# Second attention of a four-layer network: the early tiles' projection, rotation and turning moved beside the late tiles' residuals and norm

## Chip, cores and metric

One core of one Trainium2 chip. The metric is the device time of one execution in microseconds (us); the number to predict is the median over several executions of the changed kernel.

## What is computed

The input is 4 sequences of 256 tokens with 256 features, 1024 tokens in all. Four layers follow each other, each on the layer norm of its input and added to it:

```python
x = x + _L0_attn_a_ref(_layernorm(x, axis=-1), ...)   # gated linear attention, 8 heads
x = x + _L0_ffn_ref(_layernorm(x, axis=-1), ...)      # w3 (sigmoid(w1 x) * (w2 x)), ternary weights, 704 hidden
x = x + _L0_attn_b_ref(_layernorm(x, axis=-1), ...)   # 16 query heads, 8 key heads of 16, rotated, block mask
x = x + _L0_ffn_ref(_layernorm(x, axis=-1), ...)      # the same feed-forward again
```

The second attention projects each token to q, k and v, rotates q and k by position, takes the softmax of the scores inside a sequence and projects the result. With two blocks per sequence all blocks are selected, and the larger of the reference's two masks is zero everywhere, so the softmax runs over all 256 keys of a sequence.

## The kernel before

Tokens lie in 8 tiles of 128 (`NT`), two per sequence (`TT`); the early half is tiles 0 to 3 (`HTT` = 4), the late half tiles 4 to 7. Every engine has one queue, written out by hand, and runs it in order; engines wait for each other through named counters (`sems[...]`). PSUM is one tensor `bank` of 8 banks. The order of the work is thus the order of the Python code in each engine's block, and nothing reorders it.

The first feed-forward layer (s = 2) goes by halves. `up(2, g)` on PE computes hidden part g % 6 of half g // 6 for both weights into two banks (0 and 1 are not among them: the even g use 4 and 5, the odd g 2 and 3); ACT takes the sigmoid (L843), DVE multiplies (`hidden`, L1200), ACT makes the high half-precision part (`high`, L849) and DVE the low one (`low`, L1208). `up(2, g)` waits until `hidden` of g - 2 has freed its banks. `down(2, t)` projects tile t back (12 matmuls, L535) into bank 6 or 7; it waits for all parts of its half (`hl_in2`) and, from tile 2 on, until the residual of tile t - 2 has been taken out (`res_in2`). DVE adds the residual (L1213). While the late half of `up` runs, DVE makes the norm of the early tiles for the second attention in small steps between its other work (`norm_steps(3, 0, ...)`, the last of them the four normalised tiles `xn`, L988). The norm of the late tiles comes behind their residuals, in one piece: statistics per tile (L1314), their aggregation (L1317), Ln and Exp on ACT (L902, L904), one Newton round of three small operations (L234 to L236) and four `xn` tiles (L1324).

The second attention starts on PE with `turn(3, 0, ...)`: 8 transposes (L345) of the early `xn` tiles into two banks; ACT copies the two banks to `xnT` (`turned`, L718). `qkv(t)` projects a tile (L570) from `xnT`; ACT copies q and k (L882) and v (L886) out; POOL makes the products with cosine and sine (one operation L1417, two L1420); DVE adds them (`rotate`, two operations, L1266) into `rot`; PE turns the result (`turn_qk`, L582 and L586); ACT copies q and k, turned, to `qT` and `kT` (L891, L894). Then `row_pair(p)` computes scores of a pair of heads (L614, small matmuls with 32 rows of input) and DVE takes their row maxima (`row_max`, L1276). 24 of the 32 row pairs are interleaved with the tiles: tile t's turn of the loop holds the row pairs of tile t - 2, four each, `turn_qk(t)` and `qkv(t + 2)` between them. The maxima are needed before the softmax loop (`scores`, `values`, `project_o`) that follows. The first two row pairs write banks 0 to 3.

Ahead of this loop the queues hold, before the change: on PE `turn(3, 0, 0)`, `down` of the tiles 4 to 7, `qkv(0)`, `qkv(1)`, `turn(3, 1, 6)`; on ACT a table load (L898), the copy of the turned early half, the copies of `qkv(0)`, Ln and Exp of the late norm, the copies of `qkv(1)`, the copy of the turned late half; on DVE the late residuals with their statistics, the norm, the four `xn` tiles, `rotate(0)` and `rotate(1)`; on POOL the products of tile 0, 1, 2 and so on as soon as the copies are there. SP's queue plays no part here: all weights were loaded in the first tenth of the run.

## Time and profile before

| | us |
|---|---|
| median of 3 runs | 373.52 (372.40, 373.52, 377.49) |
| the profiled execution | 374.67 |
| its span, first to last instruction | 372.9 |
| mean granted TensorE clock | 0.959 |
| end of the last but one `up` of the early layer to start of row pair 2 | 195.86 to 230.37 |

The busy shares and rows further down are those of the profiled execution. Its span leaves 1.8 us around it, and its time is 1.15 us above the median.

In the rows, PE is the matrix engine and PEld its weight load, DVE the vector engine, ACT the scalar engine, POOL GpSimd. An item names the line of the kernel, the operation, what it writes `<-` reads, and how many instructions are merged (`xN`). Matmuls overlap by some 0.1 us, so a merged row is a little longer than the time it takes from its neighbours.

### The profile page before, as it was taken

The numbers are of one execution on the slowest core, as the hardware profiler recorded it, in microseconds if no ns is written. First come the engines' busy times: TensorE is split into PE (matmuls) and PEld (weight loads), VectorE is DVE, ScalarE is ACT, GpSimd is POOL, SyncE is SP. The second block draws the span as 40 slices with busy tenths as digits, with TensorE's granted clock in tenths as the row PEclk, the third lists the DMA queues.
The fourth block names the chain that finished last, engine by engine and source line by source line (L and its number), as shares of the span: only waits on it lengthen the run. The fifth ranks groups of instructions, "written<-read, shape, count | busy, mean of one in ns | idle before, by whom it ended". The sixth has DMA issues, their size and how long they took to land.

```text
span 372.9 us, 9079 instructions
## 1 busy us (share of the span) xinstructions
PE 320.6 (86%) x3810; PEld 204.0 (55%) x3810; DVE 253.8 (68%) x598; ACT 175.0 (47%) x324; POOL 37.3 (10%) x55
## 2 busy tenths in 40 slices
PE   1899999999999889794997777887889999796997
PEld 1376979688797769441644344545543332342454
DVE  6942877778766977679685536888758428449372
ACT  1348955658575553753145123121266467525260
POOL 3000301101010000200000317222000000000000
PEclk9999999999999999998798969999699999989899
DMA  7970000000000000000000000000000000000002
GB/s 226 317 274 0 4 4 3 4 2 4 2 4 2 4 2 4 3 2 0 0 3 0 0 0 3 0 4 2 2 2 3 1 3 0 2 0 0 28 3 84
DMA packets 7136, 9.28 MB, mean 25 GB/s; under 512 B 1220, under 2 KB 5956, under 8 KB 7096
## 3 DMA queue, kind: packets, MB, share of 16 engines
q1 hardware_dynamic: 7096, 8.70, 7.1%
q8 instruction: 30, 0.49, 0.5%
q14 instruction: 10, 0.08, 0.1%
HBM read 7.59 MB, written 1.05 MB: 23 GB/s over the span
## 4 chain that ended last, share of the span: by engine, by line
PE 58%; DVE 25%; ACT 10%; issue 4%; DMA 1%; SPq 0%; POOL 0%; DVEq 0%; ACTq 0%
PE bank L400 10%; PE bank L535 7%; PE bank L523 6%; PE bank L614 6%; DVE nmx L1276 5%; PE bank L633 4%; PE bank L645 4%; PE bank L570 4%; DVE scratch L1200 2%; DVE region L1208 2%; PE bank L657 2%; PE bank L425 2%; PE bank L391 2%; PE bank L491 2%; PE bank L345 2%
## 5 line engine op out<-in xcount | busy, mean ns | idle before, releaser
L1276 DVE TENSOR_REDUCE nmx<-bank 128x4 f32<-128x1024 f32 x32 | 37.8, 1209 | 13.5 <-PE bank L614 13.4
L523 PE MATMUL bank<-xnT,W 128*128 128x512 f16 (+1 forms) x192 | 44.0, 383 | 2.0 <-DVE scratch L1200 1.8
L918 ACT ACTIVATE scratch<-bank 128x512 f32<-128x512 f32 x64 | 33.5, 600 | 22.6 <-PE bank L633 22.6
L614 PE MATMUL bank<-region 32*128 32x256 f32 x256 | 31.2, 430 | 8.3 <-DVE nmx L1276 8.1
L535 PE MATMUL bank<-W,region 128*128 128x256 f16 x192 | 29.8, 310 | 5.6 <-DVE region L1208 5.4
L400 PE MATMUL bank<-xnT,Wq 128*128 128x128 f32 x256 | 32.0, 279 | 2.0 <-DVE scratch L1148 1.9
L523 PEld LDWEIGHTS bank<-xnT,W 128*128 128x128 f16 (+1 forms) x192 | 18.4, 100 | 27.1 <-issue 9.3
L400 PE MATMUL bank<-xnT,Wk 128*128 128x128 f32 x256 | 32.6, 283 | 0.7 <-ACT scratch L825 0.7
L400 PEld LDWEIGHTS bank<-xnT,Wk 128*128 128x128 f32 x256 | 31.5, 199 | 3.1 <-ACT scratch L825 1.8
L614 PEld LDWEIGHTS bank<-region 32*128 32x128 f32 x256 | 19.7, 199 | 23.5 <-DVE nmx L1276 20.1
L400 PEld LDWEIGHTS bank<-xnT,Wq 128*128 128x128 f32 x256 | 30.1, 192 | 4.0 <-DVE scratch L1148 3.4
L843 ACT ACTIVATE scratch<-bank 128x512 f32<-128x512 f32 (+1 forms) x24 | 14.3, 595 | 35.0 <-PE bank L523 33.9
L535 PEld LDWEIGHTS bank<-W,region 128*128 128x128 f16 x192 | 18.2, 108 | 17.1 <-issue 11.3
L633 PE MATMUL bank<-region 32*128 32x512 f32 x128 | 25.5, 639 | 0.0
L1200 DVE SCALAR_TENSOR_TENSOR scratch<-bank,scratch 128x512 f32<-128x512 f32 (+1 forms) x24 | 16.5, 688 | 10.5 <-ACT scratch L843 10.3
L345 PE MATMUL bank<-cf,xn 128*128 128x128 f32 x64 | 10.7, 309 | 13.2 <-DVE xn L988 10.2
L645 PE MATMUL bank<-scratch,vo 128*32 128x512 f32 x128 | 17.8, 636 | 3.8 <-DVE scratch L1293 3.1
L1394 POOL TENSOR_TENSOR y<-vgS,cs 128x256 f32<-128x256 f32 x8 | 4.9, 617 | 138.8 <-DVE cs L1187 138.8
L891 ACT ACTIVATE region<-bank 128x512 f32<-128x512 f32 x8 | 4.8, 598 | 28.2 <-PE bank L582 28.2
L345 PEld LDWEIGHTS bank<-cf,xn 128*128 128x128 f32 x64 | 7.8, 155 | 17.4 <-issue 15.5
L1213 DVE SCALAR_TENSOR_TENSOR Xe<-bank,Xo 128x256 f32<-128x256 f32 x16 | 6.8, 422 | 15.1 <-PE bank L535 15.0
L849 ACT ACTIVATE region<-scratch 128x512 f16<-128x512 f32 (+1 forms) x24 | 14.9, 622 | 3.6 <-DVE scratch L1200 3.6
(151 smaller groups left out, 550.5 us busy)
## 6 DMA issues: line engine op xcount, KB each, us to landing
Wk<-in_wk SPq DMA_DIRECT2D x1, 1024.0 KB, 6.6
Wq<-in_wq SPq DMA_DIRECT2D x1, 1024.0 KB, 7.4
out<-Xe SPq DMA_DIRECT2D x8, 128.0 KB, 1.7
region<-in_w1t SPq DMA_DIRECT2D x1, 704.0 KB, 8.2
region<-in_w2t SPq DMA_DIRECT2D x1, 704.0 KB, 9.3
region<-in_w3t SPq DMA_DIRECT2D x1, 640.0 KB, 9.8
Xe<-in_x SPq DMA_DIRECT2D x4, 128.0 KB, 2.1
Xe<-in_x SPq DMA_DIRECT2D x1, 512.0 KB, 3.7
```

What stands on the lines that cost most here:

```text
L345: last = nc.tensor.transpose(bank[:, b0 + k, t * P:(t + 1) * P], xn[:, c * HTT + t, k * P:(k + 1) * P], ident)
L400: last = nc.tensor.matmul(bank[:, 4 + hb, (h % HH) * P:(h % HH + 1) * P], w[:, k, h * DK:(h + 1) * DK], xnT[:, k, t * P:(t + 1) * P], star ...
L523: last = nc.tensor.matmul(bank[0:r, up_bank(g) + j, :], w[:, k, m * P:m * P + r], xp[:, k, c * HT:(c + 1) * HT], start=(k == 0 and part == ...
L535: last = nc.tensor.matmul(bank[:, 6 + t % 2, 0:D], hp[0:r, m, t * P:(t + 1) * P], W3[0:r, m, :], start=(m == 0 and part == 0), stop=(m == ...
L570: last = nc.tensor.matmul(bank[:, 4 + t % 2, :], xnT[:, k, t * P:(t + 1) * P], Wqkv[:, k, :], start=(k == 0), stop=(k == KC - 1))
L614: last = nc.tensor.matmul(bank[:, b0 + j % 2, i * T:(i + 1) * T], qT[rows, 2 * half + i, k0 + qt * P:k0 + (qt + 1) * P], kT[rows, half, k0 ...
L633: nc.tensor.matmul(dst, kT[rows, half, k0 + kt * P:k0 + (kt + 1) * P], qT[rows, 2 * half:2 * half + 2, k0:k0 + T], start=True, stop=True). ...
L645: last = nc.tensor.matmul(bank[j * VT:(j + 1) * VT, 7, :], vo[:, b * TT + kt, 2 * j + hw, :], prob[:, (GROUP * w + 2 * kt + j // 2) % SLOT ...
L849: nc.scalar.activation(hTh[0:r, m, c * HT:(c + 1) * HT], hf[0:r, g % 2, :], ACT.Copy).then_inc(sems[f"hh_in{s}"], 1)
L918: nc.scalar.activation(prob[:, u % SLOTS, i, :], bank[:, SCORE_BANKS[s % RING], :], ACT.Exp, scale=HD ** -0.5).then_inc(sems["prob_in"], 1)
L1200: nc.vector.scalar_tensor_tensor(out=hf[0:r, g % 2, :], in0=bank[0:r, up_bank(g) + 1, :], scalar=HS / XS, in1=sg[0:r, g % 2, :], op0=ALU.m ...
L1276: nc.vector.tensor_reduce(to[:, 2 * pair:2 * pair + 2, half, :], bank[:, b0:b0 + 2, :].rearrange("p j (i k) -> p j i k", i=2), AX_X, ALU.m ...
```

## The change

The early half of the second attention gets its own room and its own place in the queues. `xaT` is the storage of `Wk`, which the first attention no longer needs, so that the turned tokens need not wait for the last readers of `xnT`. PE turns the early half ahead of the last `up` (g = 11), and ACT copies it ahead of that `up`'s sigmoid. `qkv(0)` and `qkv(1)` stand ahead of the four late `down` tiles; they wait for `hidden` of g = 10 only. On DVE `rotate(0)` stands ahead of the late residuals and `rotate(1)` between them. `turn_qk(0)` waits for the last residual, as it writes the banks 6 and 7 that `down` used. The turn of the late half moves behind `qkv(3)`, to the banks 2 and 3, and the second row pair waits for its copy. The copied q and k move from part 3 of the scratch tensor, which the hidden layer still uses, to part 8.

```diff
--- before.py
+++ after.py
@@ -117,6 +117,7 @@
         resg = Xo[0:GS + 3, NT // 2:, :].rearrange("p t d -> p (t d)")
         xn = sb("xn", [P, NT, D])
         xnT = sb("xnT", [P, KC, NTOK])
+        xaT = Wk
         xh = xnT[:, 0, :].bitcast(F16).rearrange("p (k t) -> p k t", k=KC)
         xl = xnT[:, 1, :].bitcast(F16).rearrange("p (k t) -> p k t", k=KC)
         st6 = sb("st6", [P, NT, 6])
@@ -142,7 +143,7 @@
         hf = scratch[:, 3, :].rearrange("p (s t) -> p s t", s=2)
 
         rot = scratch[:, 0:2, 0:RT * P]
-        qk, ra, rb = (scratch[:, j, 0:2 * QK].rearrange("p (a h d) -> p a h d", a=2, d=HD) for j in (3, 4, 5))
+        qk, ra, rb = (scratch[:, j, 0:2 * QK].rearrange("p (a h d) -> p a h d", a=2, d=HD) for j in (8, 4, 5))
         oq = scratch[:, 8, 0:512]
         oS = scratch[:, 8, 512:512 + T]
         oT = scratch[:, 9, :].rearrange("p (a k q) -> p a k q", a=2, k=KC)
@@ -557,6 +558,8 @@
             down(2, 2)
             down(2, 3)
             for g in range(FT, UPS):
+                if g == UPS - 1:
+                    turn(3, 0, 0, "xT3_ps")
                 up(2, g)
 
 
@@ -565,9 +568,9 @@
                 if t >= 2:
                     pe.wait_ge(sems["v_in"], t - 1)
                 else:
-                    pe.wait_ge(sems["hid_in2"], UPS)
+                    pe.wait_ge(sems["hid_in2"], UPS - 1)
                 for k in range(KC):
-                    last = nc.tensor.matmul(bank[:, 4 + t % 2, :], xnT[:, k, t * P:(t + 1) * P], Wqkv[:, k, :],
+                    last = nc.tensor.matmul(bank[:, 4 + t % 2, :], xaT[:, k, t * P:(t + 1) * P], Wqkv[:, k, :],
                                             start=(k == 0), stop=(k == KC - 1))
                 last.then_inc(sems["qkv_ps"], 1)
 
@@ -577,7 +580,7 @@
                     pe.wait_ge(sems["qT_in"], t)
                     pe.wait_ge(sems["kT_in"], t)
                 else:
-                    pe.wait_ge(sems["xT3_in"], 2 * KC)
+                    pe.wait_ge(sems["res_in2"], NT)
                 for r in range(QB):
                     last = nc.tensor.transpose(bank[:, 6, r * P:(r + 1) * P],
                                                rot[:, t % 2, r * P:(r + 1) * P], ident)
@@ -592,7 +595,7 @@
                 at = SLOTTED.index((kind, i))
                 if at < 2:
                     pe.wait_ge(sems["hid_in2"], UPS)
-                    pe.wait_ge(sems["xT3_in"], KC)
+                    pe.wait_ge(sems["xT3_in"], KC * (at + 1))
                 elif at < PAIRS_EARLY:
                     pe.wait_ge(sems["max_in"], at - 1)
                 elif SLOTTED[at - 1][0] == "row":
@@ -659,17 +662,14 @@
                                                 start=(k == 0), stop=(k == KC - 1))
                 last.then_inc(sems["bo_ps"], 1)
 
-            turn(3, 0, 0, "xT3_ps")
-            down(2, 4)
-            down(2, 5)
-            down(2, 6)
-            down(2, 7)
             pe.wait_ge(w_att, 112)
             qkv(0)
             qkv(1)
-            pe.wait_ge(sems["res_in2"], NT)
-            turn(3, 1, 6, "xT3_ps")
+            for t in range(HTT, NT):
+                down(2, t)
             for t in range(NT):
+                if t == TT:
+                    turn(3, 1, 2, "xT3_ps")
                 rows = pairs_at(t)
                 for p in rows[0:2]:
                     row_pair(p)
@@ -712,10 +712,10 @@
 
         @block.scalar
         def _(act):
-            def turned(ps, done, c, b0):
+            def turned(ps, done, c, b0, to):
                 act.wait_ge(sems[ps], c + 1)
                 for k in range(KC):
-                    nc.scalar.activation(xnT[:, k, c * HT:(c + 1) * HT], bank[:, b0 + k, :],
+                    nc.scalar.activation(to[:, k, c * HT:(c + 1) * HT], bank[:, b0 + k, :],
                                          ACT.Copy).then_inc(sems[done], 1)
 
             def turned_low(i):
@@ -773,7 +773,7 @@
 
 
             act.preload_act_table_set("natural_log_exp_and_others")
-            turned("xnT_ps", "xnT_in", 0, 4)
+            turned("xnT_ps", "xnT_in", 0, 4, xnT)
             act.wait_ge(padded, 3)
             turned_low(0)
             magnitude(0)
@@ -817,7 +817,7 @@
                 last.then_inc(sems["vbd_in"], 1)
                 nc.scalar.activation(vgS[:, :], bank[:, 6, :], ACT.Copy).then_inc(sems["vg_in"], 1)
                 if n == 0:
-                    turned("xnT_ps", "xnT_in", 1, 2)
+                    turned("xnT_ps", "xnT_in", 1, 2, xnT)
                 if n:
                     root_y(n - 1)
                 for hb in range(2):
@@ -868,6 +868,8 @@
             high(2, 5)
             part_high(2, 1)
             for g in range(FT, UPS):
+                if g == UPS - 1:
+                    turned("xT3_ps", "xT3_in", 0, 0, xaT)
                 sigmoid(2, g)
                 if g > FT:
                     high(2, g - 1)
@@ -896,15 +898,15 @@
                                      ACT.Copy).then_inc(sems["kT_in"], 1)
 
             act.preload_act_table_set("natural_log_exp_and_others")
-            turned("xT3_ps", "xT3_in", 0, 0)
             qkv_in(0)
+            qkv_in(1)
             act.wait_ge(sems["agg_in3"], 1)
             nc.scalar.activation(na[:, :], mv[:, HTT:, 1], ACT.Ln, bias=eps[:, :]).then_inc(sems["lv_in3"], 1)
             act.wait_ge(sems["lv_in3"], 1)
             nc.scalar.activation(ny[:, :], na[:, :], ACT.Exp, scale=-0.5).then_inc(sems["root_in3"], 1)
-            qkv_in(1)
-            turned("xT3_ps", "xT3_in", 1, 6)
             for t in range(NT):
+                if t == TT:
+                    turned("xT3_ps", "xT3_in", 1, 2, xaT)
                 turned_qk(t)
                 if t + 2 < NT:
                     qkv_in(t + 2)
@@ -1308,7 +1310,10 @@
                                             ALU.add).then_inc(sems["res_in3"], 1)
 
 
+            rotate(0)
             for t in range(HTT, NT):
+                if t == HTT + 2:
+                    rotate(1)
                 residual(2, t)
                 dve.wait_ge(sems["res_in2"], t + 1)
                 nc.vector.bn_stats(st6[:, t, :], X[2][:, t, :]).then_inc(sems["stat_in3"], 1)
@@ -1323,12 +1328,11 @@
             for t in range(HTT, NT):
                 nc.vector.tensor_scalar(xn[:, t, :], X[2][:, t, :], mv[:, t, 0:1], ny[:, t - HTT:t - HTT + 1],
                                         ALU.subtract, ALU.mult).then_inc(sems["xn_in3"], 1)
-            rotate(0)
             for t in range(NT):
                 rows = pairs_at(t)
                 for p in rows[0:2]:
                     row_max(p)
-                if t + 1 < NT:
+                if 0 < t < NT - 1:
                     rotate(t + 1)
                 for p in rows[2:]:
                     row_max(p)
```

PE's queue before, from the first `down` tiles of the early half to the loop (L345 turns of normalised tiles, L523 `up`, L535 `down`, L570 `qkv`, L582 and L586 turns of q and k, L614 row pairs):

```order
L345 MATMUL bank<-cf,xn 128x128 x8
L535 MATMUL bank<-W,region 128x256 x24
L523 MATMUL bank<-xnT,W 128x512 x40
L523 MATMUL bank<-xnT,W 64x512 x8
L345 MATMUL bank<-cf,xn 128x128 x8
L535 MATMUL bank<-W,region 128x256 x48
L570 MATMUL bank<-Wqkv,xnT 128x512 x4
L345 MATMUL bank<-cf,xn 128x128 x8
L582 MATMUL bank<-cf,scratch 128x128 x4
L586 MATMUL bank<-cf,scratch 128x128 x2
L570 MATMUL bank<-Wqkv,xnT 128x512 x2
```

The same place now (L346, L524, L536, L573, L585 and L589 are the same lines, moved by the edit):

```order
L346 MATMUL bank<-cf,xn 128x128 x8
L536 MATMUL bank<-W,region 128x256 x24
L524 MATMUL bank<-xnT,W 128x512 x40
L346 MATMUL bank<-cf,xn 128x128 x8
L524 MATMUL bank<-xnT,W 64x512 x8
L573 MATMUL bank<-Wqkv,Wk 128x512 x4
L536 MATMUL bank<-W,region 128x256 x48
L585 MATMUL bank<-cf,scratch 128x128 x4
L589 MATMUL bank<-cf,scratch 128x128 x2
L573 MATMUL bank<-Wqkv,Wk 128x512 x2
```

The turn of the early half stands before the last `up` and the first two projections before the 48 matmuls of `down`; the turn of the late half has left this place.

DVE's queue before, from the last low part of the hidden layer on (L1208 `low`, L1213 residual, L1314 statistics, L1317 aggregation):

```order
L1208 TENSOR_TENSOR region<-scratch,region 64x512
L1213 SCALAR_TENSOR_TENSOR Xe<-bank,Xo 128x256
L1314 BN_STATS st<-Xe 128x6
L1213 SCALAR_TENSOR_TENSOR Xe<-bank,Xo 128x256
L1314 BN_STATS st<-Xe 128x6
L1213 SCALAR_TENSOR_TENSOR Xe<-bank,Xo 128x256
```

DVE's queue now (L1210, L1215, L1319 are those lines, L1268 is the rotation, two rows for one tile):

```order
L1210 TENSOR_TENSOR region<-scratch,region 64x512
L1268 TENSOR_TENSOR scratch<-scratch 128x4x4x16
L1268 TENSOR_TENSOR scratch<-scratch 128x4x2x16
L1215 SCALAR_TENSOR_TENSOR Xe<-bank,Xo 128x256
L1319 BN_STATS st<-Xe 128x6
L1215 SCALAR_TENSOR_TENSOR Xe<-bank,Xo 128x256
L1319 BN_STATS st<-Xe 128x6
L1268 TENSOR_TENSOR scratch<-scratch 128x4x4x16
L1268 TENSOR_TENSOR scratch<-scratch 128x4x2x16
L1215 SCALAR_TENSOR_TENSOR Xe<-bank,Xo 128x256
```

The rotation of tile 0 stands ahead of the residual of tile 4, that of tile 1 ahead of the residual of tile 6.

## Rows read from the trace of the kernel before

**Rows 1.** The page: busy time, share of the span, instructions.

```profile
PE 320.6 (86%) x3810; PEld 204.0 (55%) x3810; DVE 253.8 (68%) x598; ACT 175.0 (47%) x324; POOL 37.3 (10%) x55
```

**Rows 2.** Windows: length; busy PE, PEld, DVE, ACT, POOL; clock; DMA share, GB/s.

```profile
199.31:201.07 1.76, 0.01 (x2) 0.01 (x1) 1.60 (x3) 1.51 (x3) 0.00 (x0) 1.00 0.00 0
201.07:208.74 7.67, 7.67 (x49) 4.68 (x49) 2.56 (x6) 1.61 (x3) 0.00 (x0) 0.78 0.00 0
...
212.37:214.95 2.58, 0.00 (x1) 0.03 (x1) 2.51 (x4) 0.66 (x2) 2.50 (x4) 1.00 0.00 0
...
218.61:225.64 7.03, 7.03 (x20) 3.77 (x20) 0.00 (x0) 2.30 (x6) 1.64 (x3) 0.69 0.01 2
```

**Rows 3.** Chain of waits where the loop begins: start, length, what.

```profile
226.30 1.44 DVE scratch L1266 x2
...
227.78 0.66 PE bank L582 x4
...
230.37 1.09 PE bank L614 x16
```

**Rows 4.** Timeline of PE: start, length, engine, line; in brackets idle before.

```profile
183.68 3.10 PE L535 MATMUL bank<-W,region 128*128 128x256 f16 x24
...
196.40 1.89 PE L523 MATMUL bank<-xnT,W 128*64 128x512 f16 x8 [0.54 <-DVE scratch L1200]
...
198.22 1.09 PE L345 MATMUL bank<-cf,xn 128*128 128x128 f32 x8
...
208.67 3.70 PE L570 MATMUL bank<-Wqkv,xnT 128*128 128x512 f32 x8
```

**Rows 5.** Timeline of ACT and POOL.

```profile
200.31 1.28 ACT L898 ACT_TABLE_LOAD   x1
...
210.69 0.49 ACT L882 ACTIVATE scratch<-bank 128x384 f32<-128x384 f32 x1 [8.00 <-PE bank L570]
...
211.24 0.30 ACT L902 ACTIVATE na<-mv,eps 128x4 f32<-128x4 f32 x1
...
212.28 1.31 POOL L1420 TENSOR_TENSOR scratch<-scratch,cf 128x192 f32<-128x192 f32 x2
...
217.38 1.09 ACT L718 ACTIVATE xnT<-bank 128x512 f32<-128x512 f32 x2 [4.31 <-PE bank L345]
...
219.73 0.60 ACT L891 ACTIVATE region<-bank 128x512 f32<-128x512 f32 x1 [1.27 <-PE bank L582]
...
220.22 0.38 ACT L894 ACTIVATE region<-bank 128x256 f32<-128x256 f32 x1
...
226.38 1.20 POOL L1417 TENSOR_TENSOR scratch<-scratch,cf 128x384 f32<-128x384 f32 x1
```

**Rows 6.** Timeline of DVE.

```profile
190.68 0.16 DVE L978 TENSOR_TENSOR na<-ny 128x4 f32<-128x4 f32 x1
...
194.93 0.73 DVE L988 TENSOR_SCALAR xn<-Xe,mv,ny 128x256 f32<-128x256 f32 x2
...
208.78 0.42 DVE L1213 SCALAR_TENSOR_TENSOR Xe<-bank,Xo 128x256 f32<-128x256 f32 x1 [0.63 <-PE bank L535]
...
209.70 0.38 DVE L1317 BATCH_NORM_AGGREGATE mv<-st 128x2 f32<-128x6 f32 x4
...
211.87 0.47 DVE L234 TENSOR_TENSOR na<-ny 128x4 f32<-128x4 f32 x1 [1.59 <-ACT ny L904]
...
213.64 2.86 DVE L1324 TENSOR_SCALAR xn<-Xe,mv,ny 128x256 f32<-128x256 f32 x4
...
216.42 1.15 DVE L1266 TENSOR_TENSOR scratch<-scratch 128x256 f32<-128x256 f32 x4
```

**Rows 7.** Windows further on in the loop; columns as in rows 2.

```profile
251.74:257.15 5.41, 4.11 (x39) 2.75 (x38) 4.28 (x9) 0.66 (x2) 2.26 (x3) 1.00 0.00 0
257.15:260.57 3.42, 2.72 (x20) 1.61 (x20) 3.39 (x6) 0.87 (x2) 0.00 (x0) 1.00 0.02 5
260.57:267.39 6.82, 6.82 (x40) 4.98 (x40) 4.39 (x8) 0.87 (x2) 0.00 (x0) 0.50 0.01 2
```

## Prediction

> **What bounds the kernel now.** I read the page first: PE is busy for 86% of the span, DVE for 68% [rows 1]. An average over a kernel of several stages prices nothing, so I went on to the stage that the diff touches, from the end of the first feed-forward layer's `up` to the loop over token tiles of the second attention, and cut it into windows at the places where PE stops or restarts [rows 2]. The reader is to see four things there. From 199.31 to 201.07 PE is idle: it has turned the early half of the normalised tokens and waits for the last low part of the hidden layer. From 201.07 to 208.74 the four late `down` tiles run with a granted clock of 0.78. From 212.37 to 214.95 PE is idle again, while DVE is busy 2.51 us and POOL 2.50 us of 2.58: this is the norm of the late tiles, side by side with the rotation products. Then PE turns the late half, and from 218.61 to 225.64 it is busy throughout, turning q and k of tiles 0 and 1 and projecting tiles 2 and 3, at a mean clock of 0.69, that is partly at 1.2 GHz.
>
> The chain of waits [rows 3] shows where the stage hands over to the loop: rotation of tile 2 at 226.30, its turns at 227.78, the scores of row pairs 2 and 3 at 230.37. From there each tile repeats the same pattern of turns, projection, row pairs and row maxima. So I price the change by one number: how much earlier than 230.37 row pair 2 starts. Everything behind it hangs on PE, DVE and ACT.
>
> **The work is the same; its order changes.** No instruction is added or removed. With durations at full clock, PE has to do this after `up(10)` ends at 195.86 [rows 4]: 8 turns of the early half, 1.09; `up(11)`, 1.89; `qkv(0)` and `qkv(1)`, 3.70; the four `down` tiles, twice 3.10 (24 matmuls took 3.10); three groups of turns of q and k plus a projection, 2.59 each (227.78 to 230.37) [rows 3]; 8 turns of the late half, 1.09; row pairs 0 and 1, 1.09 as the 16 matmuls at 230.37 took. Sum 1.09 + 1.89 + 3.70 + 6.20 + 7.77 + 1.09 + 1.09 = 22.8 us. Before took 230.37 - 195.86 = 34.5 us for it, so 11.7 us are waits and half clock. The question is how much of them stays.
>
> **The new order, step by step** (on the clock of the trace of before, each engine in its new queue order). The last two early `xn` tiles are ready at 195.66 [rows 6], just before `up(10)` ends, so the turns moved ahead of `up(11)` find their input: 195.86 to 196.9. `up(11)` ends at 198.8 instead of 198.3, which puts the hidden layer's last part 0.5 us later. The 1.76 us in which PE waited for it are now filled by `qkv(0)` and `qkv(1)`. Their input is the ACT copy of the turned half (two instructions, 1.09 us [rows 5]), done at 198.1, in the room of `Wk`, which nothing reads any more; they end at 202.4. The last low part is there at 201.6, so `down(4)` and `down(5)` follow without a gap, to 205.5. I take full clock, since the pause that stood ahead of the fall to 0.78 [rows 2] is gone.
>
> Here the change adds a wait. DVE runs its queue in order, and `rotate(0)` now stands ahead of `residual(4)`; behind it are all four residuals, and `down(6)` waits for `residual(4)` to free its bank. ACT copies q and k of tile 0 only after the high part of `up(11)` and the table load, which ended at 201.59 [rows 5] and now at 202.1. From the start of this copy to the end of POOL's three products before took 213.59 - 210.69 = 2.90 us [rows 5]: the products are there at 205.0. `rotate(0)` beside POOL's products of the next tile took 1.44 us for two instructions [rows 3]; four of them alone took 1.15 [rows 6], so 0.6 for two. I take 1.44, since POOL goes on with tile 1 at once: `rotate(0)` ends at 206.45, `residual(4)` (0.42 [rows 6]) at 206.9. PE waits from 205.5 to 206.9, 1.4 us (0.6 if the rotation is not slowed). `rotate(1)`, ahead of `residual(6)`, has its input at most 2.9 us after tile 0's, at 207.9, and is through by 209.0 while `down(6)` and `down(7)` run to 210.0; a delay under 0.5 us would not show.
>
> `residual(7)` ends at 210.5 and lets PE turn q and k of tile 0: 0.5 us of waiting. From the residual to the aggregated statistics before took 210.08 - 208.78 = 1.30 [rows 6], so 211.35. Before, the Ln on ACT started 1.16 us later than they were there (211.24), as ACT stood at the copy of `qkv(0)`; both copies now lie ahead, long done, so Ln runs at once, and Newton starts 0.63 later (211.24 to 211.87) [rows 5, 6], at 212.05. Beside POOL one Newton step took 0.47 and the four `xn` tiles 2.86; alone the same step took 0.16 and two tiles 0.73 [rows 6]. POOL is idle until tile 2's copy, so I take the short ones: `xn` is done at 214.1.
>
> PE meanwhile: turns of tile 0 and `qkv(2)`, to 213.1; ACT's copies of the turned q and k take 0.87 together (219.73 to 220.60) [rows 5], done at 212.85; turns of tile 1 and `qkv(3)`, to 215.7; turns of the late half to 216.75; `row_pair(0)` to 217.3. `row_pair(1)` waits for the ACT copies of the late half, now in banks 2 and 3 (1.09 [rows 5]): 218.0 to 218.6, a wait of 0.7 us. Tile 2's products are ready at 216.05 (213.15 + 2.90) and its rotation at 217.5 at the latest, ahead of PE. The turns of tile 2 start at 218.6 where before had 227.78, and `row_pair(2)`, 2.59 later, at 221.2 instead of 230.37: 9.2 us earlier. The other sum: 22.8 + 0.5 (`residual(7)`) + 1.4 + 0.7 = 25.4 against 34.5 gives 9.1. I take off 0.1 for hand-overs that before has no row for: **9.0 us**.
>
> **Shared ports.** Before shows DVE slowed next to POOL: 0.72 us for an `xn` tile against 0.37, and 0.72 against 0.29 for an instruction of the rotation [rows 3, 6]. The Trainium skill, "SBUF — State Buffer", section "SBUF: two separate sides", states that the port pair which DVE shares with GpSimd is an exclusive lock, held for a whole instruction. It speaks against this change at one place: tile 1's first product (1.20 us [rows 5]) runs beside `residual(4)`. If the lock holds the residual up by all of it, the gain is 7.8; if the residual, which reads PSUM, does not take the lock, it stays at 9.
>
> **Rivals.**
> 1. *TensorE falls to half clock in the new order.* For: from 215.7 to 219.5 PE does only turns and small 32-row score matmuls. Before, the clock fell at 260.57, after a window in which PE was busy 2.72 of 3.42 us with just these two, and stayed at 0.50 for 6.8 us [rows 7]. Against: from 251.74 to 257.15 the same two ran at full clock. Half clock over 6.8 us costs at most 3.4; PE waits 1.3 of 5.4 us in such a stretch [rows 7], which can take up part, so 2.1 to 3.4, and I take 2.3. Gain 6.7: **366.8 us**. The Trainium skill, "TensorE: Matmul & The Clock Gate", section "Part 4: PE-mode transpose", says that turns do not count as busy as matmuls do. By that rule this fall is likelier than the bare rows make it, at the same price.
> 2. *POOL and DVE run into each other.* `residual(4)` is held up by a product (1.2), or tile 2's rotation comes after PE is ready for it (its margin is 1.1). Gain 7.8: **365.7 us**.
> 3. *The wait on the rotation eats the gain; slower than before.* Place: `rotate(0)` at the head of DVE's queue. Every microsecond by which POOL's products of tile 0 come after 205.0 moves `down(6)` and all behind it by one. It turns slower at 9.0 us, if they come at 214.0; slower by 2% at 221.5. Against: they took 2.9 us before, and their input precedes `down` in the new order. **376 us** if they came 11.5 us late.
> 4. *Clock dips elsewhere fall in other places when all behind moves.* The one over the late `down` tiles cost 7.67 - 6.20 = 1.5 us [rows 2, 4]; one more or one less widens the range and is no case of its own.
>
> **How the numbers follow.** The profiled execution took 374.67 us around its span of 372.9; the three runs shown have a median of 373.52, 1.15 less, and the forecast goes by it: 373.5 - 9.0 = 364.5 us (a profiled one 365.7). Chances: the forecast 0.60, rival 1 0.25, rival 2 0.12, rival 3 0.03. Low end: the rotation not slowed, 0.8, and one dip fewer, 1.5: 362.2. High end: rival 1 and a dip: 368.3. Two per cent, about what a measurement of this kernel can tell from no change, are 7.5 us, so the border is 366.05: nine tenths of the forecast's chance lie below it, a third of rival 1's and over half of rival 2's, 0.54 + 0.08 + 0.07 = 0.69 faster; slower 0.03; within 0.28.
>
> **What would show it.** Right: no idle PE between `up(11)` and the end of `down(5)`; clock 1.0 over the four `down` tiles; a wait of 1 to 1.5 us before `down(6)`, released by the residual; Newton steps at 0.16 and `xn` at 0.37 each; the turns of tile 2 near 218.6 and row pair 2 near 221.2; the same distance from row pair 2 to the end as before. Wrong: a clock of 0.5 anywhere between 200 and 222, `rotate(0)` ending after 208, or row pair 2 at 221 with a total gain under 7, which would mean that the loop or the tail gives it back.

## Result and the profile after

| | before | after |
|---|---|---|
| median on the same chip | 373.26 us | 368.34 us |
| ratio (see below), 95% interval | | 0.9742 [0.9686, 0.9798] |
| the profiled execution (span) | 374.67 (372.9) | 364.10 (362.3) |
| end of `up(10)` to start of row pair 2 (195.86 to 230.30; 194.42 to 219.61) | 34.44 | 25.19 |
| from there to the end of the span | 142.6 | 142.7 |

The changed kernel is faster. Its four executions took 364.10, 364.51, 372.17 and 372.32 us with a mean granted clock of 0.972, 0.972, 0.945 and 0.945, so its median, 4.9 us under that of before, lies between two groups. The medians here and below are over all executions; the ratios leave out those that are over 1.5% longer than the fastest of the same kernel, and so speak of the first group alone, whose 364.3 us are 9.0 under before. Of the second group no execution was profiled.

The two profiled executions differ by 10.57 us: 9.25 in the stretch of the change, and 1.44 ahead of it (`up(10)` ends at 194.42 instead of 195.86), where both kernels have the same code and queues.

The windows of the changed kernel (columns as in [rows 2]) stand for the stretch of the change and for three stretches behind it, the first of which is shown once more in part (224.26 to 228.48):

```profile
194.28:219.68 25.40, 23.04 (x131) 13.51 (x129) 16.31 (x37) 11.62 (x26) 9.68 (x12) 1.00 0.00 1
219.68:252.00 32.32, 26.41 (x187) 15.64 (x188) 25.94 (x42) 6.12 (x16) 9.01 (x12) 0.95 0.01 2
...
224.26:228.48 4.22, 4.22 (x13) 2.03 (x11) 2.62 (x4) 0.87 (x2) 0.00 (x0) 0.60 0.00 0
...
252.00:258.60 6.60, 6.60 (x38) 4.38 (x36) 4.07 (x8) 0.87 (x2) 0.00 (x0) 0.50 0.01 2
258.60:362.30 103.70, 91.19 (x560) 40.70 (x556) 61.60 (x146) 50.62 (x93) 0.00 (x0) 0.98 0.03 11
```

In the stretch of the change PE is busy 23.04 of 25.40 us at full clock. The falls of the clock over `down` and over the turns of tile 0 [rows 2] are gone. Behind it the clock falls at 252.00 for 6.60 us, as before had a fall of 6.8 [rows 7], a little earlier now. There is also a new one, from about 224 to 228 us: the projection there takes 3.27 us instead of 1.88, and this round of the loop 8.87 us instead of the 7.18 of before, whose clock was 1.00 from row pair 2 (230.30) to 260 us. Near its end the kernel before has a fall in its turn:

```profile
345.00:350.00 5.00, 4.26 (x22) 2.54 (x22) 2.26 (x4) 1.01 (x2) 0.00 (x0) 0.66 0.03 10
```

The changed kernel runs at 1.00 from 335 to 345 us, where this place has moved to. The equal distances from row pair 2 to the end (142.6 and 142.7) are thus the sum of one fall more and one fall less.

The timeline of PE, from the turns of the early half to row pair 2 (start, duration, engine, line, operation, count, and the idle time ahead with what ended it):

```profile
194.25 1.04 PE L346 MATMUL bank<-cf,xn 128*128 128x128 f32 x8
195.22 1.91 PE L524 MATMUL bank<-xnT,W 128*64 128x512 f16 x8
197.06 3.70 PE L573 MATMUL bank<-Wqkv,Wk 128*128 128x512 f32 x8
200.60 3.10 PE L536 MATMUL bank<-W,region 128*128 128x256 f16 x24
205.29 3.09 PE L536 MATMUL bank<-W,region 128*128 128x256 f16 x24 [1.59 <-DVE Xe L1215]
208.99 0.63 PE L585 MATMUL bank<-cf,scratch 128*128 128x128 f32 x4 [0.61 <-DVE Xe L1215]
...
213.77 1.04 PE L346 MATMUL bank<-cf,xn 128*128 128x128 f32 x8
214.74 1.13 PE L617 MATMUL bank<-region 32*128 32x256 f32 x8
216.03 1.13 PE L617 MATMUL bank<-region 32*128 32x256 f32 x8 [0.16 <-issue]
...
219.61 1.16 PE L617 MATMUL bank<-region 32*128 32x256 f32 x16
```

`qkv(0)` and `qkv(1)` (L573) now fill the pause ahead of `down` [rows 2]. PE stops three times: 1.59 us before `down(6)`, 0.61 before the turns of tile 0, 0.16 between the first two row pairs. The late norm no longer stops it: its turns (213.77) follow tile 1's projection without a gap.

The timeline of DVE and, below it, of ACT and POOL over the same time tells where the 1.59 us come from:

```profile
203.39 1.42 DVE L1268 TENSOR_TENSOR scratch<-scratch 128x256 f32<-128x256 f32 x2 [3.53 <-POOL scratch L1424]
204.74 0.41 DVE L1215 SCALAR_TENSOR_TENSOR Xe<-bank,Xo 128x256 f32<-128x256 f32 x1
205.18 0.43 DVE L1319 BATCH_NORM_STATS2 st<-Xe 128x6 f32<-128x256 f32 x1
...
206.31 0.61 DVE L1268 TENSOR_TENSOR scratch<-scratch 128x256 f32<-128x256 f32 x2
...
210.40 0.16 DVE L235 TENSOR_TENSOR na<-ny 128x4 f32<-128x4 f32 x1 [0.47 <-ACT ny L906]
...
210.99 1.38 DVE L1329 TENSOR_SCALAR xn<-Xe,mv,ny 128x256 f32<-128x256 f32 x4
```

```profile
199.16 1.28 ACT L900 ACT_TABLE_LOAD   x1
200.45 0.49 ACT L884 ACTIVATE scratch<-bank 128x384 f32<-128x384 f32 x1
```

```profile
202.04 1.32 POOL L1424 TENSOR_TENSOR scratch<-scratch,cf 128x192 f32<-128x192 f32 x2
203.43 1.23 POOL L1421 TENSOR_TENSOR scratch<-scratch,cf 128x384 f32<-128x384 f32 x1
204.63 1.36 POOL L1424 TENSOR_TENSOR scratch<-scratch,cf 128x192 f32<-128x192 f32 x2
```

Read it backwards from PE's wait: `down(6)` starts at 205.29, behind `residual(4)` (204.74); this stood in DVE's queue behind `rotate(0)` (203.39), which waited for POOL's last product (203.36), whose chain starts at ACT's copy of q and k (200.45), right behind the table load (199.16). DVE was idle for 3.53 us, the last of them with `residual(4)` ready behind the rotation: `down(4)` and `down(5)` ran from 200.60 to 203.7. Beside POOL's product at 204.63 the residual took 0.41 and the statistics 0.43, as they do alone, while the rotation beside the product at 203.43 took 0.71 an instruction and the one at 206.31, with POOL idle, 0.31. Newton's step took 0.16 and an `xn` tile 0.35 where before had 0.47 and 0.72 [rows 6].

### The profile page after: what moved, and what is told of

The parts are those of the page before. It is cut to its first block, busy times and chain, and to the rows that moved or that the text cites. A ratio compares the mean times of both kernels' runs of the same rounds, so it can differ in the third digit from the quotient of the medians.

```text
span 362.3 us, 9078 instructions
## 1 busy us (share of the span) xinstructions
PE 315.7 (87%) x3810; PEld 201.7 (56%) x3810; DVE 251.9 (70%) x598; ACT 174.7 (48%) x324; POOL 37.5 (10%) x55
## 4 chain that ended last, share of the span: by engine, by line
PE 59%; DVE 24%; ACT 10%; issue 4%; DMA 1%; POOL 0%; SPq 0%; DVEq 0%; ACTq 0%; POOLq 0%
PE bank L401 10%; PE bank L524 8%; PE bank L617 7%; PE bank L536 6%; DVE nmx L1278 5%; PE bank L636 4%; PE bank L648 4%; PE bank L573 3%; PE bank L660 2%; DVE scratch L1202 2%; DVE region L1210 2%; PE bank L426 2%; PE bank L492 2%; PE bank L346 2%; PE bank L392 2%
## 5 line engine op out<-in xcount | busy, mean ns | idle before, releaser
L524 PE MATMUL bank<-xnT,W 128*128 128x512 f16 (+1 forms) x192 | 44.4, 385 | 1.5 <-DVE scratch L1202 1.3
L617 PE MATMUL bank<-region 32*128 32x256 f32 x256 | 32.3, 426 | 8.3 <-DVE nmx L1278 8.0
L524 PEld LDWEIGHTS bank<-xnT,W 128*128 128x128 f16 (+1 forms) x192 | 18.5, 101 | 26.4 <-issue 8.9
L401 PE MATMUL bank<-xnT,Wk 128*128 128x128 f32 x256 | 31.8, 278 | 0.7 <-ACT scratch L825 0.7
L401 PEld LDWEIGHTS bank<-xnT,Wk 128*128 128x128 f32 x256 | 30.6, 194 | 3.1 <-ACT scratch L825 1.8
L536 PE MATMUL bank<-W,region 128*128 128x256 f16 x192 | 26.4, 285 | 5.2 <-DVE region L1210 3.4
L536 PEld LDWEIGHTS bank<-W,region 128*128 128x128 f16 x192 | 17.0, 100 | 15.3 <-issue 12.7
L346 PE MATMUL bank<-cf,xn 128*128 128x128 f32 x64 | 9.8, 297 | 10.2 <-DVE xn L990 10.2
L755 ACT ACTIVATE ysq<-yb 128x256 f32<-128x256 f32 x8 | 3.3, 415 | 28.4 <-DVE yb L1028 28.4
L1210 DVE TENSOR_TENSOR region<-scratch,region 128x512 f16<-128x512 f32 (+1 forms) x24 | 16.3, 681 | 0.3
```

The costliest lines, as they stand in the source:

```text
L346: last = nc.tensor.transpose(bank[:, b0 + k, t * P:(t + 1) * P], xn[:, c * HTT + t, k * P:(k + 1) * P], ident)
L401: last = nc.tensor.matmul(bank[:, 4 + hb, (h % HH) * P:(h % HH + 1) * P], w[:, k, h * DK:(h + 1) * DK], xnT[:, k, t * P:(t + 1) * P], star ...
L524: last = nc.tensor.matmul(bank[0:r, up_bank(g) + j, :], w[:, k, m * P:m * P + r], xp[:, k, c * HT:(c + 1) * HT], start=(k == 0 and part == ...
L536: last = nc.tensor.matmul(bank[:, 6 + t % 2, 0:D], hp[0:r, m, t * P:(t + 1) * P], W3[0:r, m, :], start=(m == 0 and part == 0), stop=(m == ...
L617: last = nc.tensor.matmul(bank[:, b0 + j % 2, i * T:(i + 1) * T], qT[rows, 2 * half + i, k0 + qt * P:k0 + (qt + 1) * P], kT[rows, half, k0 ...
L1210: nc.vector.tensor_tensor(hTl[0:r, m, tok], hf[0:r, g % 2, :], hTh[0:r, m, tok], ALU.subtract).then_inc(sems[f"hl_in{s}"], 1)
```

## Experiments

Twelve runs were made in three groups, each beside the kernel before on the same chip (its medians: 374.81, 373.38 and 374.66 us): the first four below, from the repeat to the rotations behind the late `xn`; then `down` ahead of `qkv` and the three with four fills; then the last four. "The stretch" is always the time from the end of `up(10)` to the start of row pair 2: 34.44 before, 25.19 after.

### The changed kernel again

> The changed kernel once more, timed in five rounds. My theory: its gain of 9 us is made between the end of up(10) and row pair 2 (25.4 us there instead of 34.5) and nothing is given back behind it, so most executions lie near 364 us, 2.5% under before, and the mean clock is 0.97. Rival: two of its four first executions took 372 us at a mean clock of 0.945; if the new order itself brings TensorE to half clock now and then, such executions come back here in a share of about a half, and before shows none.

Measured: 368.89 us, ratio 0.9737 [0.9670, 0.9805]; stretch 25.20. The six executions: 364.66, 365.30, 365.64 at a mean clock of 0.967 to 0.972, and 372.14, 372.34, 373.50 at 0.945. With the first four, five of ten near 365 and five near 372. Of the 33 executions of the kernel before beside the three groups, 25 had a mean clock of 0.954 to 0.959 and took 372.25 to 375.7 us, and 8 had 0.937 to 0.946 and took 377.4 to 380.4. The same code runs at two levels of the mean clock in both kernels, but in the changed one the lower level came in half of the executions instead of a quarter; with ten and 33 of them this difference can be chance. In the profiled execution (365.64 us) the clock falls once more near the end than in the first (0.57 from 337 to 341 us), and from row pair 2 to the end it takes 144.3 us instead of 142.7.

### The wait before `down(6)`: rotation behind the residuals

```diff
-            rotate(0)
             for t in range(HTT, NT):
-                if t == HTT + 2:
-                    rotate(1)
                 residual(2, t)
...
+                if t == HTT + 1:
+                    rotate(0)
...
+            rotate(1)
             dve.wait_ge(sems["root_in3"], 1)
```

> Changed kernel, but on DVE rotate(0) stands behind the residual and statistics of tile 5 and rotate(1) behind the aggregation, so that no residual waits for POOL. Theory (the wait of PE before down(6), 1.59 us in the trace of after, is on the path): that wait goes to 0, the stretch from up(10) to row pair 2 goes from 25.4 to 23.8 us and the time falls by 1.6 us. Rival (the late norm or ACT's copies end last there anyway): PE waits elsewhere instead, the stretch stays at 25 us or more, time as after within 0.5.

The timeline of PE, from `down(4)` to the turns of tile 0:

```profile
201.46 6.13 PE L536 MATMUL bank<-W,region 128*128 128x256 f16 x48
208.20 0.63 PE L585 MATMUL bank<-cf,scratch 128*128 128x128 f32 x4 [0.61 <-DVE Xe L1215]
```

The four `down` tiles run as one block of 48 matmuls, no wait within. Stretch 23.54, 1.65 less than the changed kernel, where 1.59 was the wait. With the rotations behind the residuals the wait is gone, so it hung on their place in the queue. But the executions took 363.20, 371.48, 372.60, 372.72, 375.33 and 381.42 us: only one is at the upper level of the clock (0.972), 1.5 to 2.4 us under the three of the changed kernel there (364.66 to 365.64), and the median shows no gain. The windows around the start of the softmax loop of the profiled one (372.60, mean clock 0.940) show where it lost most:

```profile
245.00:252.00 7.00, 5.33 (x38) 3.37 (x38) 6.89 (x12) 0.87 (x2) 1.54 (x3) 1.00 0.01 2
252.00:273.80 21.80, 21.00 (x101) 11.21 (x102) 11.09 (x16) 6.21 (x13) 0.00 (x0) 0.53 0.01 2
```

The clock stays at about half for 21.8 us where the changed kernel's profiled execution had 6.6. The fall ahead of it is longer too (0.52 over the 7 us from 222), and from row pair 2 to the end it took 152.0 us instead of 142.7. Ahead of the long fall PE was busy 5.33 of 7.00 us, with turns, projection and 32-row score matmuls; in the changed kernel it was 6.00 of the 7.00 us ahead of 252.

### The same wait from ACT's side: table load behind the copies

```diff
-            act.preload_act_table_set("natural_log_exp_and_others")
             qkv_in(0)
             qkv_in(1)
+            act.preload_act_table_set("natural_log_exp_and_others")
```

> Changed kernel, but ACT loads its table behind the copies of qkv(0) and qkv(1) instead of ahead of them, so the copies start 1.28 us earlier. Theory: POOL's products and with them rotate(0) and residual(4) come 1.28 us earlier, the wait before down(6) shrinks from 1.59 to 0.3 us, stretch 24.1 us, time 1.3 us under after. Rival (it is the turn of down(5) or the port shared with POOL that holds residual(4)): the wait stays over 1 us and the time stays.

Timeline of PE, the second pair of `down` tiles, and in the second fence the window of the long fall:

```profile
205.66 3.09 PE L536 MATMUL bank<-W,region 128*128 128x256 f16 x24 [0.23 <-DVE Xe L1215]
```

```profile
257.70:277.50 19.80, 19.05 (x90) 10.08 (x92) 9.73 (x14) 6.19 (x12) 0.00 (x0) 0.50 0.01 2
```

The wait shrank from 1.59 to 0.23 and the stretch from 25.19 to 23.83, by the 1.3 us of the load. Times: 363.55, 372.75, 373.18, 375.30; the profiled one (375.30) has the long fall too. So the rotation comes late because of the ACT queue ahead of it, and both cures are worth what they promised inside the stretch. In the whole each has one execution at the upper level of the clock (363.20 and 363.55 us), which agrees, and nothing certain.

### What the rotation's new place is worth: rotations back behind the late `xn`

```diff
-            rotate(0)
             for t in range(HTT, NT):
-                if t == HTT + 2:
-                    rotate(1)
                 residual(2, t)
...
                                         ALU.subtract, ALU.mult).then_inc(sems["xn_in3"], 1)
+            rotate(0)
+            rotate(1)
```

> Changed kernel with the PE and ACT order kept, but rotate(0) and rotate(1) back at their old place behind the four late xn tiles. Theory: PE does not wait before down(6), but the turns of tile 0 wait for the norm: they start 2.9 us later than in after (near 211.9 on its clock), stretch 28.3 us, time 2.9 us over after: 6 of the 9 us come from the PE order alone. Rival (the gain lies mainly in the clock that stays up and the norm freed from POOL): within 1 us of after.

Timeline of PE:

```profile
201.08 6.13 PE L536 MATMUL bank<-W,region 128*128 128x256 f16 x48
211.78 1.12 PE L585 MATMUL bank<-cf,scratch 128*128 128x128 f32 x4 [4.57 <-DVE scratch L1268]
...
213.12 2.87 PE L573 MATMUL bank<-Wqkv,Wk 128*128 128x512 f32 x4
```

370.54 us, ratio 0.9883 [0.9815, 0.9951]; stretch 29.15. Of the 9.25 us that the change wins in the stretch, 5.3 are there without moving the rotations, and 4.0 hang on them: PE stands for 4.57 us instead of 1.59 + 0.61, and after this pause runs at half clock for 3.4 us, so that the turns of tile 0 take 1.12 instead of 0.63 and the projection 2.87 instead of 1.88. I expected 28.3 and had not counted this fall. The whole time lies 5.2 us over the upper three executions of the changed kernel on this chip (365.30).

### What `qkv` in the pause is worth: `down` ahead of it

On top of the last one:

```diff
-            qkv(0)
-            qkv(1)
             for t in range(HTT, NT):
                 down(2, t)
+            qkv(0)
+            qkv(1)
```

> e4_rot_old with the four late down tiles ahead of qkv(0) and qkv(1) again; of the change only the early turn ahead of up(11), the late turn behind qkv(3) and the new room are left. Theory: PE stands idle again for 2.3 us ahead of down(4) (1.76 in before plus 0.5 for up(11)), the clock falls as before over the down tiles, the Ln waits for the copy of qkv(1), and the rotation products run beside the norm again. Stretch from up(10) to row pair 2 about 33 us, time 3 to 4 us over e4_rot_old and within 1.5 us of before. Rival (what counts is the late turn, now hidden behind tiles 0 and 1, not the projections ahead of down): stretch at most 30 us.

```profile
201.39 7.66 PE L536 MATMUL bank<-W,region 128*128 128x256 f16 x48 [2.83 <-issue]
208.98 3.70 PE L573 MATMUL bank<-Wqkv,Wk 128*128 128x512 f32 x8
217.94 1.11 PE L585 MATMUL bank<-cf,scratch 128*128 128x128 f32 x4 [5.25 <-DVE scratch L1268]
...
219.27 3.62 PE L573 MATMUL bank<-Wqkv,Wk 128*128 128x512 f32 x4
```

381.52 us, ratio 1.0209 [1.0159, 1.0259]: slower than before, by 1.6 to 2.6%. The pause of 2.83 us ahead of `down` is back, and with it the slow `down` block (7.66 instead of 6.13 for 48 matmuls), as in [rows 2]; a second pause of 5.25 us is followed by another half-clock piece. Stretch 35.27, 6.1 more than with `qkv` first. Behind it the kernel takes 148.9 us instead of 142.7, with this window:

```profile
264.50:284.70 20.20, 19.45 (x92) 10.06 (x90) 9.44 (x13) 6.19 (x12) 0.00 (x0) 0.50 0.01 2
```

All four executions had a mean clock of 0.933 to 0.937. I had expected the time of before within 1.5 us; the 35.27 would have allowed it, the long fall did not.

### Filling PE's waits, in the kernel before and in the changed one

In the loop over tiles PE waits 1.3 us per tile for the row maxima [rows 7]. From tile 2 on, four matmuls of 128x512 whose result nobody reads go there, into a bank that is free. The reference does not ask for them.

```diff
                 for p in rows[2:]:
                     row_pair(p)
+                if t >= TT:
+                    pe.wait_ge(sems["v_in"], min(t + 2, NT))
+                    for _ in range(4):
+                        nc.tensor.matmul(bank[:, 4 + (t + 1) % 2, :], W1[:, 0, 0:P], W2[:, 0, 0:512],
+                                         start=True, stop=True)
```

> Kernel before with 4 extra dense fp16 matmuls (128 rows, 512 columns, results thrown away) behind the last row pair of each tile from tile 2 on, where PE waits 1.3 us for the row maxima. Theory: they fit into that wait (4 x 0.22 us), the loop's period stays 7.2 us, and the clock does not fall between row pair 2 and the softmax loop (in before it stood at 0.50 from 260.6 to 267.4). Time 2 to 3 us under before. Rival: the fall there does not come from what PE runs in the loop, and stays; then the time is before's or up to 1 us more.

> Changed kernel with the same 4 extra matmuls per tile. Theory: clock 1.0 from up(10) to the softmax loop, the falls at 224 and 252 of the trace of after are gone, and so are the executions of 372 us; time 361 us, and 9.2 us under e6_before_fill, with the stretch still 25.2 us: the change's gain taken without clock falls behind it. Rival (part of the 10 us between before and after is the luck of where the clock falls): the distance to e6_before_fill is under 7 us.

> e2_rot_behind with the same 4 extra matmuls per tile. Theory: the wait ahead of down(6) is gone and no clock fall hides it: 1.6 us under e7_after_fill, about 359.5 us. Rival: the wait saved is handed back by a wait of the same size in the loop: equal to e7_after_fill within 0.5.

| kernel | executions, us | ratio [95%] | stretch | behind it |
|---|---|---|---|---|
| before + fills | 367.39, 367.95, 368.71, 373.95 | 0.9845 [0.9789, 0.9902] | 32.34 | 139.1 |
| after + fills | 361.20 to 364.83 (6) | 0.9712 [0.9664, 0.9759] | 25.19 | 140.6 |
| rotations behind + fills | 361.47 to 363.88 (6) | 0.9701 [0.9660, 0.9742] | 23.55 | 140.7 |

Timeline of PE in the changed kernel with fills (L684), one period of the loop, and below it the windows of that kernel:

```profile
220.98 1.16 PE L617 MATMUL bank<-region 32*128 32x256 f32 x16
222.07 1.04 PE L684 MATMUL bank<-W 128*128 128x512 f16 x4
223.44 2.26 PE L617 MATMUL bank<-region 32*128 32x256 f32 x16 [0.33 <-DVE nmx L1283]
...
228.16 1.16 PE L617 MATMUL bank<-region 32*128 32x256 f32 x16
```

```profile
182.00:220.98 38.98, 36.42 (x203) 20.39 (x200) 26.69 (x71) 16.66 (x35) 9.65 (x12) 1.00 0.00 1
220.98:332.00 111.02, 101.61 (x657) 47.54 (x656) 77.98 (x171) 49.31 (x97) 9.05 (x12) 1.00 0.01 1
332.00:340.00 8.00, 7.10 (x31) 3.62 (x32) 3.29 (x6) 1.42 (x3) 0.00 (x0) 0.57 0.05 16
```

Of the kernel before with fills, `down` in the timeline of PE, and the window of its one fall behind row pair 2:

```profile
200.01 6.14 PE L535 MATMUL bank<-W,region 128*128 128x256 f16 x48 [1.76 <-DVE region L1213]
```

```profile
320.00:325.00 5.00, 5.00 (x26) 1.65 (x19) 2.37 (x6) 0.02 (x1) 0.00 (x0) 0.66 0.01 3
```

The fills take what was waiting (0.33 us is left of it), the period stays 7.18 us (220.98 to 228.16), and the clock is 1.00 from 182 to 332 us. In twelve executions with the change and the fills none is near 372, nor in the 14 of the later versions with four fills. The stretch is the same 25.19, and the median goes from 368.3 to 363.2: the short falls between row pair 2 and the softmax loop are gone, which the executions near 364 to 365 show by 1 to 2 us, and so are the executions near 372. Not all is settled by it: one execution of the kernel before with fills took 373.95 us (mean clock 0.963 instead of 0.977), and was not profiled.

The fills also give the change a fairer measure, since both kernels are then without the falls between row pair 2 and the softmax loop: by the two ratios it is worth 5.0 us. Three things separate this from the 9.25 us of the stretch.

- In the kernel before with fills `down` took 6.14 us at full clock, behind a pause of 1.76; in the one without, 7.67, behind 1.75 [rows 2]. Up to there the two kernels have the same code. The fall over `down` is thus not in every execution, and 34.44 - 32.34 = 2.1 us of the 9.25 come from where the clock fell in the one profiled execution of before. The stretches with fills differ by 7.15.
- Behind row pair 2 it gives back 1.5 us (140.6 against 139.1). The clock falls there once in each profiled execution, for 3.4 us in the kernel before with fills (0.66 over 320 to 325) and for 6.9 in the changed one (0.57 over 332 to 340), and 3.5 us more at half clock are worth 1.7.
- Ahead of the stretch, in the same code, `up(10)` ended 1.0 us later in this execution (195.79 against 194.80).

What decides where these falls lie, and how long they are, stays open.

### One fill instead of four

The same lines with `range(1)`.

> The changed kernel with one extra matmul in each tile of the loops instead of four (0.26 us of a wait of 1.3). If filling the wait is a matter of dose, the falls to a clock of 0.50 return in part: executions near 364 and some near 372, median 364 to 368. If any dense matmul in the wait is enough: all executions near 363, no fall from 222 to 320. The stretch stays 25.2 in both.

Six executions of 364.99 to 366.34 us, ratio 0.9768 [0.9747, 0.9790]; stretch 25.2. Windows of the profiled one:

```profile
194.65:219.85 25.20, 22.84 (x127) 13.32 (x124) 16.19 (x37) 11.62 (x26) 9.65 (x12) 1.00 0.01 2
...
251.00:258.00 7.00, 6.66 (x39) 4.41 (x38) 4.78 (x8) 0.87 (x2) 0.00 (x0) 0.58 0.01 2
```

Neither theory holds alone: the falls at 224 (a projection of 3.18 us) and at 251 us are still there, as in the changed kernel, but none of the six executions is near 372. One fill went with the loss of these executions, four take the falls in this loop too, 2.1 us by the two ratios.

### The late turns ahead of tile 0, with fills

```diff
-                if t == TT:
+                if t == 0:
                     turn(3, 1, 2, "xT3_ps")
```

and the same for ACT's `turned`.

> The changed kernel with the fills, and the turns of the late half placed ahead of the turns of q and k of tile 0 (PE, with their ACT copies likewise). My theory: PE then needs the late normalised tokens, which in the changed kernel are done 3.4 us after residual(7) starts letting PE go on (208.99 to 212.4 on its clock), so PE stands idle about 3.4 us where it now works on tile 0; the late copies no longer delay row pair 1 (0.2 us back), and the norm runs with POOL's products of tile 0 and 1 as before. The stretch from the end of up(10) to row pair 2 becomes 27.9 (25.2 + 3.4 - 0.2 - what ACT's later turn copies can hide, 0.5), or up to 1.5 more if the clock falls behind the pause; the time 2.5 to 4 us above the changed kernel with fills (363.2), about 366. Rival: the place of the late turns has nothing to do with the gain, stretch 25.2 and time 363.

```profile
212.69 1.97 PE L346 MATMUL bank<-cf,xn 128*128 128x128 f32 x8 [3.07 <-DVE xn L1334]
...
220.12 1.16 PE L617 MATMUL bank<-region 32*128 32x256 f32 x16
222.26 0.66 PE L585 MATMUL bank<-cf,scratch 128*128 128x128 f32 x4 [0.98 <-DVE scratch L1273]
```

367.21 us, ratio 0.9800 [0.9763, 0.9836]; stretch 29.13, 3.9 more than with the late turns behind `qkv(3)`. PE stops 3.07 us for the norm (2.5 more than the 0.61 there), the turns behind this pause take 1.97 instead of 1.04, and tile 2's turns now wait 0.98 for their rotation; the first two row pairs, next to each other, take 1.16 together. I had expected 27.9, or up to 1.5 more with a fall of the clock. In the stretch, the place of the late turns is worth as much as the rotation's.

### Rival 3: two more copies ahead of the copy of q and k

```diff
             act.preload_act_table_set("natural_log_exp_and_others")
+            for k in range(2):
+                nc.scalar.activation(Wq[:, k, :], Wq[:, k, :], ACT.Copy)
             qkv_in(0)
```

> The changed kernel with the fills, and two more ACT copies of 128x1024 (about 1.06 us each) ahead of the copy of q and k of tile 0, in storage that nothing reads any more. My theory: rotation of tile 0 comes 2.1 us later and all of it passes through DVE's queue to residual(4) and so to down(6): wait before down(6) 1.6 to 3.7, stretch 25.2 to 27.3, time 363.2 to 365.3. This is rival 3's mechanism at a dose of 2.1 us: one for one. Rival: slack elsewhere in the stretch takes it up and the stretch stays under 26.

```profile
201.26 3.10 PE L536 MATMUL bank<-W,region 128*128 128x256 f16 x24
207.83 4.66 PE L536 MATMUL bank<-W,region 128*128 128x256 f16 x24 [3.47 <-DVE Xe L1222]
```

365.70 us, ratio 0.9777 [0.9741, 0.9813]; stretch 28.65. The two copies put off the copy of q and k by 1.9 us, not by the 2.1 I had reckoned with. The wait before `down(6)` grew by 1.9, one for one, and the same matmuls behind it took 4.66 instead of 3.09 us, as the clock fell: 3.5 us in all in the stretch for 1.9 us of late work. With the wait of 1.59 it had not fallen.

### The fall ahead of the stretch

The clock of the changed kernel also falls around 173 to 181 us, in the first feed-forward layer, where PE has three waits (1.41 and 1.22 us ahead of the fall, 2.58 within it). On top of "rotations behind + fills" each of them gets matmuls without a reader (`busy(n)`: n of 128x512, into bank 0):

```diff
+            busy(4)
             turn_y(NT - 1)
+            busy(3)
             project_y(NT - 1)
+            busy(9)
             pe.wait_ge(sems["res_in1"], NT)
```

> The best version so far (rotations behind the residuals, with fills) and 16 extra matmuls of 0.22 us in the three waits of PE ahead of the late down tiles of the layer before, where the clock fell to 0.50 from 174 to 181. If idle PE ahead of it is what lets the clock fall there, the fall goes and up(10) ends 1.5 to 3 us earlier (at 193 to 194.5 from the start): time 359.5 to 361. If not: 362.4, or more by what of the extra matmuls does not fit in the waits (up to 1 us).

Timeline of PE, first `down` tiles, in the changed kernel and (second fence) here:

```profile
176.59 4.78 PE L536 MATMUL bank<-W,region 128*128 128x256 f16 x24 [2.58 <-DVE region L1210]
```

```profile
174.03 2.10 PE L554 MATMUL bank<-W 128*128 128x512 f16 x9
176.99 3.09 PE L536 MATMUL bank<-W,region 128*128 128x256 f16 x24 [0.85 <-DVE region L1221]
```

361.75 us over six executions (360.52 to 363.48), ratio 0.9669 [0.9642, 0.9697], the best version measured. The same 24 matmuls take 3.09 instead of 4.78 us, and `up(10)` ends at 193.1 instead of 194.4 (196.2 in the profiled execution of "rotations behind + fills"). Three of the six executions have a mean clock of 0.990 or 0.991; the other three have 0.981 or 0.982, near the 0.976 to 0.980 without these matmuls, so a fall may be left in them; they were not profiled. Against "rotations behind + fills" the two ratios differ by 1.2 us, less than their intervals can part; the profile row shows the mechanism, the whole time only agrees with it.

## Why the prediction came out as it did

Times below count from the end of `up(10)`.

- **The sum of the stretch**: 25.4 forecast, 25.19 and 25.20 measured; the gain there 9.0 against 9.25. PE's work: 22.8 forecast, 23.0 busy.
- **`down(4)` and `down(5)` without a gap, at full clock**: so (200.60, 3.10). I gave the pause filled by `qkv` as the reason. Putting `down` first again brought back both the pause (2.83) and 7.66 us for the block, but the kernel before with fills has the pause (1.76) and ran the block in 6.14. So a pause of that size can be followed by the fall and need not be; without it, none of the eleven profiled executions with `qkv` first had a fall over `down(4)` and `down(5)`.
- **The wait for `residual(4)`**: products forecast at 9.1, came at 8.9; residual done 11.0 and 10.7; wait 1.4 and 1.59. Moving the rotation, or the load, takes it away one for one.
- **Newton and `xn` freed from POOL**: 0.16 and 0.35 each, done at 18.2 forecast and 17.95 measured.
- **The first row pairs**: here two terms were off against each other. I took 1.09 us for both pairs and 0.7 for ACT's copies; the pairs took 2.35 from the start of the first to the start of tile 2's turns, with 0.16 of it a stop. ACT's copy of the late half sets them apart, and apart they take 1.13 each, where both together took 1.16 with the late turns moved ahead. The two terms missed by 0.56, and the earlier steps made it good.
- **Shared ports** (rival 2): the residual beside POOL's product took 0.41, as alone. The Trainium skill, "SBUF — State Buffer", section "SBUF: two separate sides", speaks of an exclusive lock for a whole instruction; the two-input operations on scratch agree in direction (0.71 against 0.31 an instruction), though they were not held for the whole of the product beside them (1.23); the residual, which reads PSUM, was not held at all. The 7.8 of that rival did not come.
- **Rival 3** has the slope of at least one, and was far away: copies that came 1.9 us late cost 3.5. Its border, rotation products 9 us later, would come earlier than I wrote, since the pause brings half clock with it.
- **The step that was mis-sized is the clock behind the stretch.** I wrote that all behind row pair 2 keeps its length, had the half clock of rival 1 only between 215 and 222 us and at 2.3 us, and called dips elsewhere (rival 4) "no case of its own", 1.5 us each. In the profiled execution the distance came out (142.7 against 142.6), but by luck: a fall at 224 to 228 us that before did not have, 1.7 us in one round of the loop, stands against one at 345 to 350 us that only before had. The second profiled execution has 144.3. And five of ten executions are 7 to 8 us longer, at a mean clock of 0.945. What such an execution holds is shown only in other versions, at 0.936 to 0.940 (rotations behind, load late, `down` first): 20 to 22 us near half clock at the start of the softmax loop, and for the first two 152.0 and 153.5 us behind row pair 2. That the changed kernel's are the same is likely and not shown; filling the waits removed them in 26 of 26 executions. So the forecast of 364.5 us is the time of the upper group (364.1 to 365.6), and the median, 368.34, is 3.8 above it, at the upper end of my range (368.3). Row pair 2 at its place and a total gain under 7 us was one of my signs of being wrong: it holds of the medians (4.9), and not of the upper group (9.0). The rule that I named beside rival 1 (the Trainium skill, "TensorE: Matmul & The Clock Gate", section "Part 4: PE-mode transpose") bears on just this loop of turns and 32-row matmuls. The trace agrees with it as far as the clock fell to 0.50 there after PE had been busy 5.33 of 7.00 us, at a later place than the one where I looked. The fills put matmuls into the waits, so they do not tell whether the turns or the waits let the clock fall.

What stays open: why the same code has the longer executions at some times and not at others. The two versions with shorter stretches (23.5 and 23.8 instead of 25.2) had them in five of six and three of four executions, too few to call it more often. The ends of `up(10)` differ by up to 2 us between profiled executions, so the place of every fall moves; what decides was not told apart.

## What to carry to other kernels

Filling a wait of PE with real work that has its own room (`Wk`'s storage, another bank) wins the wait, and at times the half clock behind it. Price both: pauses of 2.6, 2.8, 3.1, 3.5 and 4.6 us shown here were each followed by 0.9 to 1.7 us more in the matmuls behind them, one of 1.75 by 1.5, the same of 1.76 in another execution by nothing, and one of 1.59 by nothing. An operation that waits for another engine should not stand at the head of an in-order queue in front of work that is ready: here it cost 1.6 us, and a fix was to move it behind two of the residuals. Before judging a change by its median, look at the mean clock of every execution: a gain of 9.0 us in the upper group was 4.9 in the medians, as half of the executions ran 7 to 8 us longer. And before crediting a change with all that one profiled execution shows, ask which falls of the clock it lost or won by chance: with the waits filled in both kernels the change was worth 5.0 us.

## What the hardware showed that was not expected

Clock falls of very different length at the same place of nearly the same code, the start of the softmax loop: 6.6 to 6.8 us and 20 to 22 us, both near 0.50. In the profiled executions both are gone when the 1.3 us waits ahead are filled with four matmuls of 128x512 (0.26 us each); with one of them the short fall stayed, and no execution was near 372. The kernel before gained from the fills too: 373.38 to 368.33 us. In the softmax loop itself nothing was added. With fills ahead, the changed kernel ran at 1.00 up to 332 us, but other versions fell there sooner (from 312 us with the rotations behind, from 320 in the kernel before), so filled waits ahead do not by themselves keep the clock up in it.
